# A two-layer transformer block on one core: the second normalisation, its turn and its gate product set into the steps of the first attention

## The chip, the cores and the metric

The kernel runs on one core of a Trainium2 chip. The metric is the device time of one execution in microseconds, the median of several runs; before the change it is 575.24 us (three runs, 574.62 to 575.43). Less is better.

## What is computed

The input `x` has 8 sequences of 256 tokens of 128 features. Four sublayers follow one another, each with a residual: a linear attention of 16 heads, a routed feed-forward layer that picks tokens per expert, a softmax attention of 16 heads, and a feed-forward layer with shared and routed experts. The change touches the end of the first sublayer and the beginning of the second; cut to that, the reference is

```
x = x + L0_attn(layernorm(x))            # running sums S += k v, z += k; out = (S q) / max(z q, 1e-6)
n = layernorm(x)
gate = softmax(n @ w_gate + b_gate)      # 8 experts
mask = the two largest of each token     # ties: the first expert
route = gate * mask / (sum over the 8 sequences + 1e-6) * 8
ids = for each expert and sequence, the 128 tokens with the largest route
x = x + scatter(gelu(n[ids] @ W1 + b1) @ W2 + b2)
x = x + L1_attn(layernorm(x))            # its weights are multiplied together first ("made" products)
x = x + L1_ffn(layernorm(x))
```

All values are fp32.

## The kernel before

Tokens lie on the 128 partitions: `X[:, k, :]` is chunk k, 128 tokens by 128 features. There are 16 chunks, two to a sequence (b = k // 2; c = k % 2 is the half). Every engine has its own hand-written program; semaphores alone order them, and each engine executes strictly in its written order.

**First attention.** `chunks` walks steps p = 0 to 21 on every engine. A stage with lag l handles chunk p - l in step p, and the stages of one step run in the order of the list. For one chunk: VectorE normalises (`apply1`, L664), TensorE turns the tokens (L1045), ScalarE copies them out (L428), TensorE projects to queries, keys and values (`project1`, L1052), ScalarE makes exponentials (L433 to L440), VectorE the features (`features`, L673), POOL the key-value products (`key_values`, L334), TensorE the running sums over the tokens (`states`, L1069 for the first half of a sequence, L1071 for the second, which is preceded by `carry`, L1081). VectorE multiplies by the queries (L679), sums (L686, L687), clamps and inverts the denominator (L693, L698), divides (L703). TensorE turns the output (L1036), ScalarE copies it (L422), TensorE projects it (L1059), VectorE adds the residual (`residual1`, L709) and takes statistics (L619). The running sums use PSUM banks 0 to 2 for first halves and 3 to 5 for second halves; bank 6 holds turned tokens and outputs, bank 7 the projection. In passing, ScalarE and POOL cut later weights in two parts (L445, L342), and POOL once folds weights (`fold_out`, L349 to L353).

**Moments.** Before the steps, `moments_all(1)` takes mean and variance of the 16 chunks in two parts (4 chunks, 12 chunks; `PARTS`); POOL raises the variance to -0.5 (`root`, L323). After the steps `moments_all(2)` does the same for the second normalisation. Then, in a loop of its own (`sequences`), each sequence is normalised on VectorE (`apply1b`, L727), turned on TensorE (L1093), copied twice by ScalarE (L455, L456), multiplied by the gate weights (L1101) and copied again (L460).

**Gate and ranking.** VectorE works 24 small operations in a row, each waiting for the one before (L750 to L767), with one exponential on ScalarE; TensorE turns the route (L1150); VectorE ranks in sixteen rounds (L773, L774) and marks the chosen tokens (L775, L776). Beside it TensorE runs the hidden products (L1111, `hidden0`), the keys and values of the folded weights (L1121, `keys_values`) and the made products (L1133, `multiplied`); ScalarE does the GELUs (L470) and copies the made products (L485, L486), POOL subtracts their high parts (L365) and fills a table of biases `b2b` (L372, L374). Then the chosen tokens are spread (L1165) and multiplied out (L1173, L1174), and the second attention begins.

A product of fp32 operands shows as two rows in the trace, a turn as one.

## Time and profile before

| | |
|---|---|
| median of three runs | 575.24 us |
| the profiled execution | 574.81 us |
| its span, first to last instruction | 573.0 us |
| TensorE busy, share of the span | 516.2 us, 90% |
| VectorE | 410.5 us, 72% |
| ScalarE | 267.6 us, 47% |
| POOL (GpSimd) | 175.2 us, 31% |
| mean granted TensorE clock, of full speed | 0.961 |

All times below are microseconds from the first instruction of the profiled execution. PE is TensorE, DVE VectorE, ACT ScalarE, POOL GpSimd. The chain of waits follows the run back from its last instruction, at each step to what released it. A timeline row gives start, duration, engine, line, operation, output<-input, shapes and count, and in brackets the idle time before it with what ended it.

### The profile page before, as it was taken

The numbers are of one execution on the slowest core, as the hardware profiler recorded it, in microseconds if no ns is written. First come the engines' busy times: TensorE is split into PE (matmuls) and PEld (weight loads), VectorE is DVE, ScalarE is ACT, GpSimd is POOL, SyncE is SP. The second block draws the span as 40 slices with busy tenths as digits, with TensorE's granted clock in tenths as the row PEclk, the third lists the DMA queues.
The fourth block names the chain that finished last, engine by engine and source line by source line (L and its number), as shares of the span: only waits on it lengthen the run. The fifth ranks groups of instructions, "written<-read, shape, count | busy, mean of one in ns | idle before, by whom it ended". The sixth has DMA issues, their size and how long they took to land.

```text
span 573.0 us, 9742 instructions
## 1 busy us (share of the span) xinstructions
PE 516.2 (90%) x3250; PEld 439.5 (77%) x3250; DVE 410.5 (72%) x1095; ACT 267.6 (47%) x669; POOL 175.2 (31%) x253
## 2 busy tenths in 40 slices
PE   1898894996699999999999999999999998999994
PEld 0455552974489899899899899898899887889784
DVE  4599988487347677586677676676777875698773
ACT  1333330585256556566566566466566654213120
POOL 3556653135012122121121121211121211446555
PEclk9999998597699999999999999999999999999998
DMA  6410000000000000000000000000000000000000
GB/s 171 156 28 26 15 25 0 1 1 0 1 1 0 2 2 1 1 2 2 0 2 2 1 1 2 1 1 1 2 2 1 1 1 1 2 19 10 10 18 19
DMA packets 7055, 7.61 MB, mean 13 GB/s; under 512 B 1888, under 2 KB 5920, under 8 KB 7008
## 3 DMA queue, kind: packets, MB, share of 16 engines
q1 hardware_dynamic: 7008, 7.01, 4.0%
q8 instruction: 27, 0.44, 0.3%
q14 instruction: 20, 0.16, 0.1%
HBM read 5.96 MB, written 1.05 MB: 12 GB/s over the span
## 4 chain that ended last, share of the span: by engine, by line
PE 70%; DVE 19%; issue 5%; POOL 3%; ACT 2%; DMA 1%; SPq 0%; POOLq 0%; DVEq 0%; ACTq 0%
PE PS L1260 13%; PE PS L264 13%; PE PS L265 11%; PE PS L266 11%; PE PS L1216 5%; PE PS L1218 3%; PE PS L1081 2%; PE PS L1071 2%; DVE mid L679 2%; PE PS L1173 1%; DVE rank L774 1%; PE PS L1229 1%; PE PS L1052 1%; DVE top L773 1%; DVE early L897 1%
## 5 line engine op out<-in xcount | busy, mean ns | idle before, releaser
L390 POOL TENSOR_SCALAR_AFFINE_SELECT pT<-pT 128x256 f32<-128x256 f32 x128 | 49.0, 406 | 227.7 <-ACT pT L526 227.7
L538 ACT CAST q_hi<-PS 1x128 fp32r<-1x128 f32 x256 | 66.1, 258 | 100.7 <-PE PS L1229 98.4
L1260 PE MATMUL PS<-U,pT 128*128 128x129 f32 x768 | 96.3, 275 | 0.2 <-DVE X L845 0.2
L1260 PEld LDWEIGHTS PS<-U,pT 128*128 128x128 f32 x768 | 91.5, 193 | 0.4 <-issue 0.4
L845 DVE SCALAR_TENSOR_TENSOR X<-PS,rden,X 128x128 f32<-128x128 f32 x256 | 78.0, 346 | 4.7 <-DVE rden L839 0.2
L817 DVE TENSOR_TENSOR q_lo<-PS,q_hi 128x512 fp32r<-128x512 f32 x64 | 44.3, 692 | 41.3 <-ACT q_hi L517 40.7
L828 DVE TENSOR_REDUCE negm<-PS 128x2 f32<-128x512 f32 x64 | 44.3, 693 | 38.6 <-PE PS L1218 38.5
L526 ACT ACTIVATE pT<-PS 128x768 f32<-128x768 f32 x64 | 51.9, 812 | 24.4 <-PE PS L266 24.1
L1216 PE MATMUL PS<-x_hi,q_hi 128*128 128x256 f32 (+1 forms) x256 | 47.7, 298 | 0.0
L264 PE MATMUL PS<-q_lo,x_hi 128*128 128x512 f32 (+1 forms) x128 | 44.0, 344 | 0.5 <-ACT q_hi L538 0.5
L266 PE MATMUL PS<-q_hi,x_hi 128*128 128x512 f32 (+1 forms) x128 | 43.4, 339 | 0.0
L265 PE MATMUL PS<-q_hi,x_lo 128*128 128x512 f32 (+1 forms) x128 | 43.3, 339 | 0.0
L323 POOL TENSOR_TENSOR rstd<-veps,neghalf 128x2 f32<-128x2 f32 (+2 forms) x20 | 17.8, 888 | 80.4 <-DVE veps L645 63.5
L334 POOL TENSOR_TENSOR early<-mid,early 128x1152 f32<-128x1152 f32 x16 | 35.1, 2191 | 22.2 <-DVE early L673 22.2
L1216 PEld LDWEIGHTS PS<-x_hi,q_hi 128*128 128x128 f32 x256 | 39.4, 193 | 1.5 <-issue 1.5
L517 ACT CAST q_hi<-PS 128x512 fp32r<-128x512 f32 x64 | 37.7, 589 | 5.7 <-PE PS L266 4.3
L549 ACT COPY U<-PS 128x512 f32<-128x512 f32 x64 | 37.6, 588 | 3.8 <-PE PS L266 2.5
L264 PE MATMUL PS<-x_lo,A_hi 128*128 128x256 f32 x128 | 37.1, 290 | 1.2 <-DVE x_lo L803 1.0
L264 PE MATMUL PS<-wlo,q_hi 128*128 128x512 f32 (+1 forms) x96 | 34.1, 355 | 3.1 <-DVE early L987 2.9
L265 PE MATMUL PS<-x_hi,A_lo 128*128 128x256 f32 x128 | 36.8, 287 | 0.0
L266 PE MATMUL PS<-x_hi,A_hi 128*128 128x256 f32 x128 | 36.6, 286 | 0.0
L1218 PE MATMUL PS<-maskneg,identb 128*128 128x256 bf16 x128 | 36.3, 283 | 0.0
(205 smaller groups left out, 1205.2 us busy)
## 6 DMA issues: line engine op xcount, KB each, us to landing
U<-in_wraw SPq DMA_DIRECT2D x4, 512.0 KB, 5.5
wstage<-in_wcut SPq DMA_DIRECT2D x16, 104.0 KB, 1.9
X<-in_x SPq DMA_DIRECT2D x4, 256.0 KB, 4.1
out<-X SPq DMA_DIRECT2D x8, 128.0 KB, 1.9
expand<-in_c_expand SPq DMA_DIRECT2D x1, 256.0 KB, 3.3
wqkv<-in_wqkv SPq DMA_DIRECT2D x1, 192.0 KB, 3.3
w1a<-in_w SPq DMA_DIRECT2D x1, 128.0 KB, 2.7
w2a<-in_w SPq DMA_DIRECT2D x1, 128.0 KB, 2.4
```

The lines of the kernel that those rows point to most:

```text
L264: pe.matmul(dst, w[0], m[1], start=start, stop=False, skip_group_check=skip)
L265: pe.matmul(dst, w[1], m[0], start=False, stop=False, skip_group_check=skip)
L266: return pe.matmul(dst, w[0], m[0], start=False, stop=stop, skip_group_check=skip)
L390: last = pool.affine_select(out=blk, in_=blk, compare_op=ALU.is_ge, fill=0.0, base=0, pattern=[[0, 2], [1, 128]], channel_multiplier=-1)
L526: act.activation(pT[:, i % 2, :], PSf[:, 3 * 512:3 * 512 + 3 * S], ACT.Exp).then_inc(s["a_exp"], 1)
L538: last = act.copy(q_hi[0:1, k % RING, h, 128 * c:128 * c + 128], PS[row:row + 1, 1, 0:128])
L817: v.tensor_tensor(q_lo[:, k % RING], PS[:, 0, :].rearrange("p (h t) -> p h t", h=2), q_hi[:, k % RING].bitcast(F32), ALU.subtract).then_in ...
L828: v.tensor_reduce(negm[:, k % 2, 1, :, 0], PS[:, 1, :].rearrange("p (h t) -> p h t", h=2), AX_X, ALU.max, negate=True)
L845: last = v.scalar_tensor_tensor(out=Xb[:, b, c, :], in0=Y[:, h, c, 0:D], scalar=rden[:, k % 2, h, c, :], in1=Xb[:, b, c, :], op0=ALU.mult, ...
L1216: pe.matmul(PS[:, bank, keys * h:keys * h + keys], q_hi[:, r, h, 128 * c:128 * c + 128], x2_hi[:, b, 0:keys], start=(h == 0), stop=False, ...
L1218: last = pe.matmul(PS[:, bank, 0:2 * keys].rearrange("p (h t) -> p h t", h=2)[:, :, 128 * c:128 * c + 128], identb[:], maskneg[:, None, :] ...
L1260: last = pe.matmul(Y[:, h, c, :], pT[:, k % 2, o:o + 128], u129[:, p // 2 % RING, kt, 2 * (p % 2) + h, :], start=(kt == 0), stop=(kt == c))
```

## The change

- **First moments in three parts** of 2, 4 and 10 chunks, and the input loaded in three transfers of those sizes rather than four equal ones. The third part is taken inside step 1, behind the normalisation of chunk 1.
- **Second normalisation in the steps.** VectorE aggregates each chunk one step after its statistics (`aggregate1`, lag 7). POOL makes the factor and the shift for each sequence (`root1`, lag 7, four operations with waits between them). ScalarE normalises, with factor and shift as scale and bias (`apply1b`, lag 8, two activations per sequence). TensorE turns into the last quarter of banks 1 and 2 (`turn1`, lag 9), ScalarE copies once into a tensor of its own (`turned1`, lag 9), TensorE multiplies by the gate weights into the last quarter of bank 4 (`logits1`, lag 10), where all 16 chunks stay until the gate reads them. `chunks` now has 26 steps. `states` of first halves from chunk 8 on waits until `turned1` has left banks 1 and 2.
- **Table load.** ScalarE runs one exponential on a constant before the steps.
- **Shorter gate.** The two largest are found on the scores less their maximum rather than on the softmax, and the exponential is only waited for afterwards; 22 operations remain, and the route leaves in two halves.
- **Order of products.** First part of the keys inside the steps (`first_keys`), then its second part, five hidden products, the turn of the route, the other three hidden products, and all made products behind them. ScalarE's GELUs stand accordingly, all eight ahead of the made products. POOL fills `b2b` as soon as the route is there, ahead of all its subtractions. Several PSUM banks are renamed.

```diff
-PARTS = (slice(0, 4), slice(4, NT))
+PARTS = (slice(0, 2), slice(2, 6), slice(6, NT))
...
-            for p in range(NT + 6):
+            for p in range(NT + 10):
...
+        LG = PS[:, 4, 3 * D:4 * D].rearrange("p (n e) -> p n e", n=NT)
...
-            for n in range(4):
-                sp.dma_start(X[:, 4 * n:4 * n + 4, :], x_in[:, 4 * n:4 * n + 4, :]).then_inc(s[f"ld_x{n}"], 16)
+            for n, T in enumerate(PARTS):
+                sp.dma_start(X[:, T, :], x_in[:, T, :]).then_inc(s[f"ld_x{n}"], 16)
...
+            def root1(k, c, b):
+
+                if c == 0:
+                    return
+                T = slice(k - 1, k + 1)
+                pool.wait_ge(s["s1_mv"], k + 1)
+                pool.tensor_scalar(veps[:, T], mv[:, T, 1], LN_EPS, None, ALU.add).then_inc(s["s1_rs2"], 1)
+                pool.tensor_scalar(shift[:, T], mv[:, T, 0], -1.0, None, ALU.mult).then_inc(s["s1_rs2"], 1)
+                pool.wait_ge(s["s1_rs2"], 3 * b + 2)
+                pool.tensor_tensor(rstd[:, T], veps[:, T], neghalf[:, T], ALU.pow).then_inc(s["s1_rs2"], 1)
+                pool.wait_ge(s["s1_rs2"], 3 * b + 3)
+                pool.tensor_tensor(shift[:, T], shift[:, T], rstd[:, T], ALU.mult).then_inc(s["s1_sh"], 1)
+
+            chunks(pool, ((2, key_values), (2, cut_low), (2, fold_out), (7, root1)))
...
-            pool.wait_ge(s["s3_h"], B)
+            pool.wait_ge(s["s2_rt"], C)
             pool.memset(b2b, 0.0).then_inc(s["s3_b2"], 1)
...
+            act.activation(warm[:], ones[0:1, 0:1], ACT.Exp)
+            def apply1b(k, c, b):
+
+                if c == 0:
+                    return
+                act.wait_ge(s["s1_sh"], b + 1)
+                if b >= 1:
+                    act.wait_ge(s["s1_x1T"], b)
+                for j in range(C):
+                    n = C * b + j
+                    last = act.activation(x1n[:, j, :], X[:, n, :], ACT.Identity, bias=shift[:, n:n + 1], scale=rstd[:, n:n + 1])
+                last.then_inc(s["s1_xn1"], 1)
+
+            def turned1(k, c, b):
+
+                if c == 0:
+                    return
                 act.wait_ge(s["s1_x1T"], b + 1)
...
+                act.copy(x1T[:, b, :].rearrange("p (c t) -> p c t", c=C), PS[:, 1:3, 3 * D:4 * D]).then_inc(s["s1_x1s"], 1)
+
+            chunks(act, ((1, turned_tokens), (5, turned_output), (1, exponentials), (2, cut_high), (8, apply1b), (9, turned1)))
...
+            for i in range(B):
+                gelu(i)
             made_high(0)
...
+            moments1(0)
+            moments1(1)
...
+                if k == 1:
+                    moments1(2)
...
+            chunks(v, ((4, times_queries), (4, sums), (7, aggregate1), (6, statistics1), (0, apply1), (4, guard), (2, features), (4, attention),
+                       (5, residual1)))
...
+            link(v.scalar_tensor_tensor(out=gc[:], in0=ga[:], scalar=0.0, in1=descb, op0=ALU.is_equal, op1=ALU.mult))
+            link(v.tensor_reduce(gs[:], gc[:], AX_X, ALU.max))
+            link(v.tensor_tensor(gc[:], gc[:], over(gs), ALU.is_equal))
...
+                if c == 0 and k >= 8:
+                    pe.wait_ge(s["s1_x1s"], k // 2 - 3)
...
+            def turn1(k, c, b):
+
+                if c == 0:
+                    return
                 pe.wait_ge(s["s1_xn1"], b + 1)
...
+                pe.wait_ge(s["s1_mul"], min(2 * b + 7, NT))
+                if b >= 1:
+                    pe.wait_ge(s["s1_x1s"], b)
+                for j in range(C):
+                    last = pe.transpose(PS[:, 1 + j, 3 * D:4 * D], x1n[:, j, :], ident[:])
...
+            def logits1(k, c, b):
+
+                if c == 0:
+                    return
+                pe.wait_ge(s["s1_x1s"], b + 1)
+                pe.wait_ge(s["s1_mul"], min(2 * b + 8, NT))
+                for j in range(C):
+                    last = pe.matmul(LG[:, C * b + j, :], x1T[:, b, 128 * j:128 * j + 128], wg0[:], start=True, stop=True)
...
+            chunks(pe, ((5, turn_output), (1, turn_tokens), (3, states), (5, project_output), (1, project1), (10, logits1), (2, carry), (9, turn1),
+                        (6, first_keys)))
...
             keys_values(1)
-            hidden0(0)
-            hidden0(1)
-            multiplied(0)
-            multiplied(1)
+            for i in range(5):
+                hidden0(i)
+
+            for c in range(C):
+                pe.wait_ge(s["s2_rt"], c + 1)
+                last = pe.transpose(PS[0:B * E, 2, 128 * c:128 * c + 128], route[:, c, :, :].rearrange("p b e -> p (b e)"), ident[:])
+            last.then_inc(s["s2_rT"], 1)
+
+            for i in range(5, B):
+                hidden0(i)
+            multiplied(0)
+            multiplied(1)
```

TensorE's program in the middle of the first attention, two steps, before:

```order
L1071 MATMUL PS<-early,causal 128x384 x3
L1059 MATMUL PS<-wo,oT 128x128
L1052 MATMUL PS<-wqkv,xT 128x384
L1036 MATMUL PS<-ident,o 128x128
L1045 MATMUL PS<-ident,xn 128x128
L1069 MATMUL PS<-early,causal 128x384 x3
L1059 MATMUL PS<-wo,oT 128x128
L1052 MATMUL PS<-wqkv,xT 128x384
L1081 MATMUL PS<-early,ones 128x384 x3
```

and after, where `x1n` bears the name of the tensor it lies in, `kvT`, and the lines have moved (L1080 is the old L1071, L1078 the old L1069, L1066 the old L1059, L1059 the old L1052, L1090 the old L1081):

```order
L1080 MATMUL PS<-early,causal 128x384 x3
L1066 MATMUL PS<-wo,oT 128x128
L1059 MATMUL PS<-wqkv,xT 128x384
L1104 MATMUL PS<-ident,kvT 128x128 x2
L1043 MATMUL PS<-ident,o 128x128
L1052 MATMUL PS<-ident,xn 128x128
L1078 MATMUL PS<-early,causal 128x384 x3
L1066 MATMUL PS<-wo,oT 128x128
L1059 MATMUL PS<-wqkv,xT 128x384
L1114 MATMUL PS<-wg,x1T 128x8 x2
L1090 MATMUL PS<-early,ones 128x384 x3
```

The turn (L1104) has come in behind the projection of one step, the gate product (L1114) between projection and carry of the next.

TensorE's program from the last gate product to the made products, before:

```order
L1101 MATMUL PS<-wg,oT 128x8 x2
L1121 MATMUL PS<-wdt,U 128x128 x8
L1111 MATMUL PS<-mid,w1a 128x256 x4
L1133 MATMUL PS<-kvT,U 128x128 x8
L1150 MATMUL PS<-ident,route 64x128 x2
L1121 MATMUL PS<-wdt,U 128x128 x8
L1111 MATMUL PS<-mid,w1a 128x256 x2
```

and after, from the last output product (L1124 is the old L1121, L1144 the old L1111, L1169 the old L1150, L1156 the old L1133):

```order
L1066 MATMUL PS<-wo,oT 128x128
L1104 MATMUL PS<-ident,kvT 128x128 x2
L1114 MATMUL PS<-wg,x1T 128x8 x2
L1124 MATMUL PS<-wdt,U 128x128 x4
L1104 MATMUL PS<-ident,kvT 128x128 x2
L1114 MATMUL PS<-wg,x1T 128x8 x2
L1104 MATMUL PS<-ident,kvT 128x128 x2
L1114 MATMUL PS<-wg,x1T 128x8 x2
L1124 MATMUL PS<-wdt,U 128x128 x4
L1144 MATMUL PS<-x1T,w1a 128x256 x10
L1169 MATMUL PS<-ident,route 64x128 x2
L1144 MATMUL PS<-x1T,w1a 128x256 x6
```

Three turns and gate products are left behind the last output product, with half of the keys among them, and the turn of the route now stands behind ten hidden matrix products (five sequences) rather than four, with no made product ahead of it.

POOL's program round the weight fold, before:

```order
L342 TENSOR_TENSOR wlo<-wstage,whi 128x208
L349 COPY fold<-wdt 128x1
L350 COPY fold<-U 128x8
L352 TENSOR_TENSOR wdt<-wdt,fold 128x128
L353 TENSOR_TENSOR U<-U,fold 128x1024
L334 TENSOR_TENSOR early<-mid,early 128x1152
```

and after (L338 is the old L334, the key-value product):

```order
L357 TENSOR_TENSOR U<-U,fold 128x1024
L367 TENSOR_SCALAR veps<-mv 128x2
L368 TENSOR_SCALAR shift<-mv 128x2
L370 TENSOR_TENSOR rstd<-veps,neghalf 128x2
L372 TENSOR_TENSOR shift<-shift,rstd 128x2
L338 TENSOR_TENSOR early<-mid,early 128x1152
```

The four operations of `root1` have come in ahead of the next key-value product; in the other steps they stand behind the cut of the weights instead.

## Rows read from the trace of the kernel before

**Rows 1.** Chain of waits, 0 to 160 us: start, duration, what.

```profile
3.15 4.85 DMA X<-in_x
...
15.72 2.20 POOL early L334
...
43.86 0.29 DVE X L709
...
47.86 0.88 PE PS L1052 x2
...
53.10 0.29 DVE X L709
...
97.17 0.30 DVE X L709
...
110.77 0.30 DVE gate L750
...
118.74 0.43 PE PS L1150 x2
...
135.13 2.70 DVE selb L775
...
139.24 0.60 PE PS L1165 x2
```

**Rows 2.** Timeline of the start, VectorE, POOL and TensorE; the columns are described above.

```profile
6.11 2.78 DVE L619 BATCH_NORM_STATS2 stats<-X 128x6 f32<-128x128 f32 x12 [0.26 <-DMA X<-in_x]
8.93 0.90 DVE L632 BATCH_NORM_AGGREGATE mv<-stats 128x2 f32<-128x6 f32 x12
10.12 2.30 POOL L323 TENSOR_TENSOR rstd<-veps,neghalf 128x12 f32<-128x12 f32 x1 [3.09 <-DVE veps L635]
17.96 3.14 PE L1069 MATMUL PS<-early,causal 128*128 128x384 f32 x6 [0.41 <-POOL early L334]
```

**Rows 3.** Timeline of the pair with the weight fold, 53 to 58 us.

```profile
53.30 1.35 DVE L679 TENSOR_TENSOR mid<-PS,early 128x1152 f32<-128x1152 f32 x1
...
54.41 2.20 PE L1069 MATMUL PS<-early,causal 128*128 128x384 f32 x6 [0.39 <-POOL early L334]
54.54 0.35 ACT L445 CAST whi<-wstage 128x208 fp32r<-128x208 f32 x1
...
55.54 0.19 POOL L349 COPY fold<-wdt 128x1 f32<-128x1 f32 x1
...
56.29 2.01 POOL L353 TENSOR_TENSOR U<-U,fold 128x1024 f32<-128x1024 f32 x1
...
56.46 1.87 DVE L693 TENSOR_SCALAR den<-den 128x16 f32<-128x16 f32 x1
```

**Rows 4.** Timeline, single rows for prices: a copy, a power, a gate product.

```profile
105.61 0.37 ACT L455 COPY xT<-PS 128x256 f32<-128x256 f32 x1 [0.42 <-PE PS L1093]
...
145.22 0.69 POOL L323 TENSOR_TENSOR rstd<-veps,neghalf 128x2 f32<-128x2 f32 x1 [6.03 <-DVE veps L645]
...
216.12 0.51 PE L1290 MATMUL PS<-wg,xT 128*128 128x10 f32 x4
216.48 0.48 PE L1216 MATMUL PS<-x_hi,q_hi 128*128 128x256 f32 x2
```

**Rows 5.** Timeline of gate and ranking, TensorE, ScalarE and POOL.

```profile
110.38 3.76 PE L1121 MATMUL PS<-wdt,U 128*128 128x128 f32 x16
...
115.80 1.28 ACT L470 ACT_TABLE_LOAD   x1 [1.03 <-PE PS L1111]
117.10 1.57 ACT L470 ACTIVATE early<-PS,b1a 128x256 f32<-128x256 f32 x4
...
136.42 2.52 POOL L365 TENSOR_TENSOR N_lo<-made,N_hi 128x512 fp32r<-128x512 f32 x2
```

**Rows 6.** Busy time by stretch: stretch and length, then PE, PEld, DVE, ACT, POOL, granted clock.

```profile
95.00:100.00 5.00, 1.25 (x3) 0.69 (x3) 3.31 (x25) 0.27 (x1) 1.51 (x2) 0.50 0.00 0
100.00:115.00 15.00, 14.71 (x67) 13.87 (x68) 7.70 (x28) 7.97 (x27) 1.76 (x1) 0.50 0.00 1
```

More of the change, by code:

```diff
@@ L375, in _ @@
                                ALU.mult).then_inc(s["s3_b2"], 1)
-            for i in range(6, 8):
+            for i in range(8):
                 made_low(i)
@@ L653, in normalised @@
                 return last
-            moments_all(1)
+            moments1(0)
+            moments1(1)
             def apply1(k, c, b):
-                if isinstance(k, int) and k in (0, PARTS[1].start):
-                    v.wait_ge(s["s1_rs"], 1 + k // PARTS[1].start)
+                for part, T in enumerate(PARTS):
+                    if k == T.start:
+                        v.wait_ge(s["s1_rs"], 1 + part)
                 if from_(k, 2):
@@ L713, in statistics1, with aggregate1 @@
                 statistics(k).then_inc(s["s1_stat"], 1)
[L715 to L730 removed]
+            def aggregate1(k, c, b):
+                v.wait_ge(s["s1_stat"], k + 1)
+                v.bn_aggr(mv[:, k, :], stats[:, k, :]).then_inc(s["s1_mv"], 1)
+            chunks(v, ((4, times_queries), (4, sums), (7, aggregate1), (6, statistics1), (0, apply1), (4, guard), (2, features), (4, attention),
+                       (5, residual1)))
             link, _ = chain(v, "s2_vec")
[L734 removed]
+            v.wait_ge(s["s1_lg"], B)
             v.wait_ge(s["ld_w1"], 16 * 12)
@@ L740, in _ @@
             descb = desc[:, None, :].broadcast_to(wideE)
[L742 to L750 removed]
+            link(v.tensor_tensor(gate[:], LG, bg0[:, None, :].broadcast_to(wideE), ALU.add))
@@ L1120, in keys_values, with first_keys, hidden0 @@
                     o = 128 * (4 * (i % 2) + t)
-                    last = pe.matmul(PS[:, 6 + i % 2, 128 * t:128 * t + 128], w[:, o:o + 128], wdt[:], start=True, stop=True)
+                    last = pe.matmul(PS[:, 7 - i % 2, 128 * t:128 * t + 128], w[:, o:o + 128], wdt[:], start=True, stop=True)
                 last.then_inc(s["m_kv"], 1)
+            def first_keys(k, c, b):
+                if k != NT - 1:
+                    return
+                pe.wait_ge(s["ld_w2"], 16 * 5)
+                pe.wait_ge(s["m_fold"], 2)
+                pe.wait_ge(s["s1_phi"], NT)
+                keys_values(0)
+            chunks(pe, ((5, turn_output), (1, turn_tokens), (3, states), (5, project_output), (1, project1), (10, logits1), (2, carry), (9, turn1),
+                        (6, first_keys)))
+            def hidden0(b):
+                if b >= 2:
+                    pe.wait_ge(s["s3_g"], b - 1)
+                for half in range(2):
+                    last = pe.matmul(PS[:, b % 2, S * half:S * half + S], w1a[:, half, :], x1T[:, b, :], start=True, stop=True)
+                last.then_inc(s["s3_h"], 1)
             def multiplied(i):
```

165 lines of the change are left out of this document (51 added, 114 removed).

## The prediction

> **What bounds the kernel now.** I read the chain of waits first, then the timeline round its links, then the windows with TensorE's granted clock. The chain [rows 1] cuts the run in three. Up to the last residual at 97.17 the sixteen chunks of the first attention go by in pairs of steps. From 97.17 to 139.24, the first product of the chosen tokens (L1165), it is one serial line: normalise, turn and gate product of eight sequences (to 110.77), the gate's short VectorE operations (to the turn of the route at 118.74), the sixteen rounds of the ranking (to 135.13), two comparisons. After 139.24 comes the second attention, then the feed-forward; the edits there only rename PSUM banks. So I sum up to 139.24 and carry the difference to the end.
>
> One pair takes 9.24 us (residual at 43.86 to residual at 53.10). Its chain: VectorE multiplies, sums and ends with the features; TensorE then runs L1052 (47.86), the carry L1081 and L1071 one behind the other, then the output product that releases the next residual [rows 1]. What is put between L1052 and L1071, or ahead of L1052 by more than its slack, lengthens the pair; what is put elsewhere does not.
>
> **1. The start: 1.2 us gained.** The first key-value product on POOL begins at 15.72 [rows 1] behind the first features, which wait for ScalarE: table load, copy, exponential. After, the table is loaded before any data, and the first two chunks no longer wait for statistics of fourteen others. Next to be late is POOL itself: its third power now stands ahead of that product. The third load ends about where the fourth did, at 8.00 (3.15 + 4.85 [rows 1]), since the bytes are the same; ten statistics at 2.78/12, ten aggregates at 0.90/12 and the small addition end near 11.4; a power of ten columns out of twelve at 2.30 is 2.0, so 13.4 [rows 2]. That is 2.3 earlier. But the first products run at half the later pace: L1069 took 3.14 for six rows at 17.96, 2.20 at 54.41 [rows 2, 3]. The faster pace came only behind TensorE's first longer run of products, and that run now begins earlier by less than the job does; I give back 1.1, which is half of about 2 us more at the slow pace. Bounds 0.2 to 2.3.
>
> **2. The pairs: 2.7 us lost.** Aggregation on VectorE adds 0.90/12 = 0.075 a chunk [rows 2]; only the odd step of a pair is on the chain, so 0.08 a pair. The gate product (L1114) stands between L1059 and L1090, the old L1052 and L1081: the same kind of product took 0.36 from its start to its successor's at the fast clock (216.12; busy 0.51 [rows 4]). The third cost is a new wait. L1078, the old L1069, overwrites banks 1 and 2, and from chunk 8 on it waits until ScalarE has copied the turned tokens out of them. Before, it waited only for POOL and began at 54.41, 1.11 after the multiply at 53.30. ScalarE's queue holds the copy behind the weight cast of 0.35 at 54.54, so it begins by 54.89 and takes 0.37 [rows 3, 4]: 55.26, 0.85 later. Of that L1052 can swallow some: a pair earlier L1069 began at 45.17 and ended 2.20 later, at 47.37, then came the output product, and L1052 began at 47.86 on the features. I count 0.42 of slack, so 0.43 shows. A pair then costs 0.08 + 0.36 + 0.43 = 0.87. Two pairs pay that; the two before the first turn pay 0.08 each; the pair with the weight fold pays only the 0.36, because its features stand behind POOL anyway; the last pays 0.41, its carry waits for VectorE. Sum 0.16 + 0.36 + 1.74 + 0.41 = 2.7. The two normalising activations on ScalarE, and the turn (L1104), lie in gaps: ScalarE waits for the next turned tokens there, and TensorE for the copy above. If that cover went, they would cost about 0.75 and 0.25 a pair.
>
> POOL's four new operations a sequence have no row of their own. A copy of one column took 0.19, a power of two columns 0.69 [rows 3, 4]: so 1.3 to 2.8 with all four at one end or the other, and I take 1.5, as three are small. They start 2.24 after the multiply, where the fold's first copy stood (55.54), and the next L338 is due some 1.5 later: cover, just. Queued behind them on POOL are the next key-value product and the next cut; behind the activation that waits for them on ScalarE is everything it does for the next step.
>
> Can they hold VectorE? The clamp L693 took 1.87 where POOL's L353 ran for 2.01 beside it [rows 3], so it can be held. If it met the power of 0.69 from its start in each of five pairs, 3.4 would be lost; that is the upper bound. By place it comes about 0.1 before the power's end, and L1052 waits longer elsewhere, so I take nothing. GPSIMD Engine Reference, section Key points, in the Trainium skill says that POOL shares its SBUF interfaces with VectorE and that a VectorE operation in a two-port mode or with two SBUF inputs contends: it speaks against putting these operations beside the clamp, and the trace agrees with it; taken in each pair it would give the upper bound.
>
> **3. From the last residual to the turn of the route: 6.5 us gained.** Before, 97.17 to 118.74 is 21.57 [rows 1]. After, the last residual lies at 97.17 - 1.2 + 2.7 = 98.65, and two sequences are still to turn. I take the clock at 1.2 GHz, as granted from 100 to 115 [rows 6], because TensorE is nearly idle round the last residual, as it was from 95 to 100. In TensorE's order: turn of sequence 5 (0.5), ScalarE's copy (0.4), its gate product (0.7, twice 0.36), the four products of `first_keys` (half of sixteen rows in 3.76: 1.85 [rows 5]), turn of sequence 6 (0.5): 102.6. The last sequence's own small chain (statistics, aggregate, four POOL operations) ends by 101 and hides behind that. Then ScalarE's copy (0.4), its two activations (0.75, two of 0.37), the last turn (0.65), copy (0.4) and gate product (1.0): 105.8. The gate begins 5.0 us earlier than at 110.77.
>
> The gate itself: 7.97 before (110.77 to 118.74). Of 24 operations 22 remain, and the hop to ScalarE's exponential and back is off the line; at 0.3 each that is 6.65, so the route is ready at 112.45. But its turn stands on TensorE behind five hidden products, and those behind GELU: second half of the keys (1.85), first hidden product (1.7), table load 1.28, three GELUs at 1.57/2 each, one more hidden product (0.9, the faster clock back by then): 105.5 + 8.1 = 113.7 [rows 5]. TensorE is last by 1.3, and the shorter gate is worth nothing. So 113.75, 15.1 after the residual.
>
> ScalarE: Activation LUTs, section What ACT_TABLE_LOAD costs, in the Trainium skill gives 1283 ns and a drain of 1380 ns, 2.66 us a switch. Here the load began at 115.80 and GELU at 117.10 [rows 5], so the trace shows the first part alone; by the page the turn, and the end, would come 1.4 later.
>
> **4. After the ranking: 2.5 us gained.** The sixteen rounds stay as they are, 16.39 from the turn to L775. L775 and L776 then took 4.11 together (135.13 to 139.24), because POOL ran its table of biases and two subtractions of 1.26 (136.42) beside them [rows 1, 5]. After, the biases are done early. The GELUs now come first and the eight made products behind them, paced by POOL's 1.26 each; counted from 113.75 they end near 131.3, about one operation after L775's start at 130.15. I take 1.6: one POOL operation of 1.26 and two comparisons of less than 0.2, as nothing holds them then. Bounds: 0.4 (POOL done) and 4.1 (two in a row, as before).
>
> **Sum.** L1165's place: 139.24 - 1.2 + 2.7 - 6.5 - 2.5 = 131.75, 7.5 us earlier. The profiled execution took 574.81 (span 573.0), so 567.3; the median of the runs lies 0.4 higher, which I halve: 567.5.
>
> **Rivals.** (a) The clock stays at 2.4 GHz through the tail, because turns and gate products now fill it. Then point 3's rows halve: first keys, second keys and first hidden product give back about 3.6: 563.9. For it: more TensorE work between 90 and 100. Against: the granted 0.50 held to 115 although TensorE was busy [rows 6]. (b) The change moves work but does not hide it. Eight sequences took 97.17 to 110.77, 1.7 each. If each of five pairs pays that whole, the loop costs 8.5 instead of 2.7: 573.1. For it: every engine of the pair is in one chain. Against: only TensorE's 0.36 and the copy are on it. (c) Slower: POOL becomes the pair's bound. Its four operations stand ahead of the next key-value product, which the old L1071 needs. They cost nothing up to some 2.2 us (1.5 of gap and 0.6 of slack), then 1 us a pair for each us more, five pairs. The whole gain is gone at 3.7 us, 0.9 us an operation; at 4.2 us the time is 577.5. Against: 0.19 and 0.69 in the rows.
>
> **How the numbers follow.** The forecast, with its own spread of 565 to 570 (terms 1, 2 and 4 at their bounds, not all at once), gets 0.67; (a) 0.13; (b) 0.12; (c) 0.05; what I have not thought of 0.03. The range runs from (a) nearly to (b): 563.5 to 572.0. A measurement of this kernel can tell about 0.2% from no change, 1.2 us. (b) straddles that line: faster 0.88, same 0.06, slower 0.06.
>
> **What would show it.** The first L338 near 13.4 to 14.5. Pairs of 10.1 us from the third on, L1078 released by ScalarE's copy rather than POOL. Granted clock 0.50 round 100 to 108. The route's turn L1169 released by TensorE's own queue, not by the route, near 113.7. The two comparisons under 2 us. It would be wrong if L1080 waits for POOL, if the clock does not fall, if the clamp is held in each pair, or if the comparisons again meet a row of POOL's subtractions.

## The result, and the profile after

The changed kernel takes 569.23 us (median of four runs, 568.0 to 570.8) against 574.93 of the kernel before on the same chip: ratio 0.9898, interval 0.9873 to 0.9922. That is 5.7 us less; 7.5 were forecast, to 567.5. The profiled execution took 569.79, its span 568.1. Cut at the places that the prediction named, the two spans compare so (us):

| stretch | before | after | difference | predicted |
|---|---|---|---|---|
| start to the multiply of chunk 1 | 25.77 | 25.59 | -0.18 | -1.2 |
| to the last residual | 71.40 | 74.21 | +2.81 | +2.7 |
| to the turn of the route | 21.57 | 15.48 | -6.09 | -6.5 |
| to the first comparison | 16.39 | 16.33 | -0.06 | 0 |
| to the spread | 4.11 | 2.42 | -1.69 | -2.5 |
| to the end of the span | 433.76 | 434.07 | +0.31 | 0 |
| sum | | | -4.90 | -7.5 |

Start of the changed kernel, timeline (start, duration, engine, line, operation, shapes, and in brackets the idle time before with what ended it); it answers to [rows 2]:

```profile
8.47 2.03 DVE L635 BATCH_NORM_STATS2 stats<-X 128x6 f32<-128x128 f32 x10 [0.36 <-DMA X<-in_x]
...
11.60 2.00 POOL L327 TENSOR_TENSOR rstd<-veps,neghalf 128x10 f32<-128x10 f32 x1 [2.86 <-DVE veps L649]
13.56 2.18 POOL L338 TENSOR_TENSOR early<-mid,early 128x1152 f32<-128x1152 f32 x1
15.80 4.21 PE L1078 MATMUL PS<-early,causal 128*128 128x384 f32 x6 [0.81 <-POOL early L338]
...
25.59 1.36 DVE L697 TENSOR_TENSOR mid<-PS,early 128x1152 f32<-128x1152 f32 x1 [1.34 <-PE PS L1080]
```

The first key-value product is 2.16 us earlier than before (15.72); 2.3 had been worked out. But the first running sums behind it take 4.21 where they took 3.14 [rows 2], and the multiply of chunk 1 is 0.18 earlier only.

One pair of steps and the weight fold, timeline of the changed kernel; it answers to [rows 3]:

```profile
56.23 1.99 DVE L680 TENSOR_SCALAR xn<-X,mv,rstd 128x128 f32<-128x128 f32 x1
56.24 1.90 POOL L357 TENSOR_TENSOR U<-U,fold 128x1024 f32<-128x1024 f32 x1
...
64.72 1.35 DVE L697 TENSOR_TENSOR mid<-PS,early 128x1152 f32<-128x1152 f32 x1
...
66.21 0.36 ACT L478 COPY x1T<-PS 128x256 f32<-128x256 f32 x1
...
66.72 2.17 PE L1078 MATMUL PS<-early,causal 128*128 128x384 f32 x6 [1.16 <-ACT x1T L478]
...
69.60 0.51 PE L1114 MATMUL PS<-wg,x1T 128*128 128x8 f32 x4
...
69.96 2.18 PE L1090 MATMUL PS<-early,ones 128*128 128x384 f32 x6
```

The running sums L1078 wait for ScalarE's copy, 2.00 behind the multiply where it was 1.11, and the gate product puts 0.36 between its start and the carry's. The bracket of L1078 is the row to look for: its releaser has changed from POOL to ScalarE.

The tail, timeline of the changed kernel:

```profile
99.80 0.29 DVE L727 TENSOR_TENSOR X<-X,PS 128x128 f32<-128x128 f32 x1 [1.41 <-PE PS L1066]
...
107.54 0.29 DVE L749 TENSOR_TENSOR gate<-PS,bg 128x128 f32<-128x128 f32 x1 [6.91 <-PE PS L1114]
...
110.06 1.28 ACT L485 ACT_TABLE_LOAD   x1
111.35 1.57 ACT L485 ACTIVATE early<-PS,b1a 128x256 f32<-128x256 f32 x4
...
113.61 0.36 DVE L773 SCALAR_TENSOR_TENSOR route<-gate,dsum 128x64 f32<-128x64 f32 x2
...
115.28 0.38 PE L1169 MATMUL PS<-ident,route 128*64 128x128 f32 x2
...
128.64 5.10 POOL L380 TENSOR_TENSOR N_lo<-made,N_hi 128x512 fp32r<-128x512 f32 x4
...
131.61 1.01 DVE L782 TENSOR_SCALAR selb<-rank 64x256 bf16<-64x256 f32 x1
...
132.54 1.34 DVE L783 TENSOR_SCALAR self<-rank 64x256 f32<-64x256 f32 x1
...
134.03 0.58 PE L1187 MATMUL PS<-selb,expand 64*128 64x256 bf16 x2 [3.03 <-DVE self L783]
```

The route is ready at 113.97, but its turn has no releaser in brackets: TensorE came to it out of its own queue, 1.3 later. And the two comparisons again run beside POOL's subtractions. Busy time and granted clock (the sixth number behind the length) of the same stretches as [rows 6]:

```profile
95.00:100.00 5.00, 2.49 (x11) 1.76 (x11) 3.49 (x12) 0.93 (x3) 1.35 (x4) 0.68 0.00 0
100.00:105.00 5.00, 4.08 (x18) 3.49 (x17) 0.60 (x4) 2.10 (x6) 1.35 (x4) 0.50 0.00 0
105.00:110.00 5.00, 4.54 (x19) 4.01 (x19) 2.22 (x8) 1.93 (x5) 0.00 (x0) 0.50 0.02 5
110.00:115.00 5.00, 4.41 (x18) 3.18 (x17) 3.59 (x15) 4.46 (x10) 0.91 (x1) 0.95 0.00 0
```

### The profile page after: what moved, and what is told of

It is laid out like the page before. It is cut to its first block, busy times and chain, and to the rows that moved or that the text cites. A ratio compares the mean times of both kernels' runs of the same rounds, so it can differ in the third digit from the quotient of the medians.

```text
span 568.1 us, 9705 instructions
## 1 busy us (share of the span) xinstructions
PE 514.2 (91%) x3250; PEld 437.9 (77%) x3250; DVE 403.6 (71%) x1076; ACT 270.4 (48%) x670; POOL 183.3 (32%) x284
## 3 DMA queue, kind: packets, MB, share of 16 engines
HBM read 5.96 MB, written 1.05 MB: 12 GB/s over the span
## 4 chain that ended last, share of the span: by engine, by line
PE 73%; DVE 16%; issue 4%; ACT 2%; POOL 2%; DMA 1%; SPq 0%; POOLq 0%; DVEq 0%; ACTq 0%
PE PS L1282 13%; PE PS L266 13%; PE PS L268 11%; PE PS L267 11%; PE PS L1238 5%; PE PS L1090 3%; PE PS L1080 3%; PE PS L1240 3%; PE PS L1078 2%; PE PS L1195 1%; PE PS L1059 1%; DVE rank L781 1%; PE PS L1251 1%; DVE top L780 1%; DVE mid L697 1%
## 5 line engine op out<-in xcount | busy, mean ns | idle before, releaser
L338 POOL TENSOR_TENSOR early<-mid,early 128x1152 f32<-128x1152 f32 x16 | 35.1, 2192 | 11.5 <-DVE early L691 11.5
L327 POOL TENSOR_TENSOR rstd<-veps,neghalf 128x2 f32<-128x2 f32 (+2 forms) x19 | 14.9, 782 | 71.7 <-DVE veps L659 63.5
```

## The experiments

All are edits of the changed kernel; where lines are added, those behind them count a few higher. Executions of one kernel differ by 1.4 to 6.3 us here, so a run is judged first by the instants of its trace, then by its ratio to the kernel before on the same chip. Each trace is of one execution. Of the runs with one edit only route early and tail filled have intervals that do not overlap the change's.

| run | median us | ratio to before | interval |
|---|---|---|---|
| the change | 569.23 | 0.9898 | 0.9873 to 0.9922 |
| two parts | 568.99 | 0.9879 | 0.9857 to 0.9902 |
| warm start | 568.65 | 0.9889 | 0.9863 to 0.9915 |
| copy first | 568.06 | 0.9870 | 0.9846 to 0.9893 |
| gate product early | 569.56 | 0.9893 | 0.9871 to 0.9916 |
| fold early | 567.34 | 0.9848 | 0.9816 to 0.9881 |
| route early | 566.08 | 0.9845 | 0.9823 to 0.9866 |
| longer gate | 570.71 | 0.9914 | 0.9892 to 0.9936 |
| POOL held | 568.09 | 0.9883 | 0.9857 to 0.9909 |
| tail filled | 563.57 | 0.9814 | 0.9783 to 0.9845 |
| all fills | 561.65 | 0.9752 | 0.9720 to 0.9784 |
| combined | 560.16 | 0.9725 | 0.9690 to 0.9760 |
| combined, mended | 557.77 | 0.9666 | 0.9637 to 0.9694 |

### The start

```diff
-PARTS = (slice(0, 2), slice(2, 6), slice(6, NT))
+PARTS = (slice(0, 4), slice(4, NT))
...
-                if k == 1:
-                    moments1(2)
```

> The changed kernel, with the start as it was before: four equal loads, first moments in parts of 4 and 12 chunks, both ahead of the steps. The table load stays early. In the changed kernel's trace the first key-value product began 2.16 us earlier (13.56 against 15.72), but the multiply of chunk 1 only about 0.2 us earlier, because TensorE ran at half its later pace until about 21.5. Theory A (the start gave nothing back because TensorE's slow pace lasted longer): the first key-value product starts near 15 to 15.7, TensorE's fast pace comes near 20, and the multiply of chunk 1 is within 0.4 us of the changed kernel's 25.59; the time is within 0.4 us of the changed kernel's 569.2. Theory B (the start is worth what the prediction said, and something else ate it later): multiply of chunk 1 at 26.8 or later, time 570.4 to 571.5.

With the old start the first key-value product began at 14.37, earlier than expected: the early table load alone brought 1.35 of the 2.16. The running sums took 4.21 again, and the multiply of chunk 1 came at 25.59, the same as with the new start. Theory A, by this pair of profiles. One pair is not quite enough: the change and seven of the runs below (copy first, gate product early, fold early, route early, longer gate, POOL held, tail filled) share the changed start to the letter, and their multiply of chunk 1 came at 24.38 to 25.77, with 25.1 in the middle. What differs is when TensorE's rows get twice as fast: the third projection, behind the running sums, took 1.49 in the change and 0.81 in three of the others. So the new start is worth 0 to 1.4 us against before's single 25.77, and the old one falls inside that.

```diff
             pe.wait_ge(s["ones"], 1)
+            for _ in range(20):
+                pe.matmul(PS[:, 5, 3 * D:4 * D], ones[:], ones[:], start=True, stop=True)
```

> The changed kernel, with twenty idle products of 128x128 on a constant, on TensorE alone, ahead of its first turn; nothing reads them. Theory A (TensorE's first rows run at half pace because it had done nothing before, and that ate the start's gain): the first running sums take about 2.1 us rather than 4.21, the multiply of chunk 1 comes at 22.5 to 23 rather than 25.59, and the time falls by 2.5 to 3.1 us, to 566.1 to 566.7. Theory B (the pace rises at its own time, whatever TensorE does before): rows as before, time 569.2 within 0.4; if the idle products run past 9.2 us they delay the first turn, and it is slower by that, up to 1.5.

Timeline of TensorE in this run:

```profile
1.13 6.93 PE L1095 MATMUL PS<-ones 128*128 128x128 f32 x40 [1.13 <-POOL ones L317]
...
9.75 0.91 PE L1059 MATMUL PS<-wqkv,xT 128*128 128x384 f32 x2 [0.35 <-ACT xT L440]
...
15.59 4.09 PE L1078 MATMUL PS<-early,causal 128*128 128x384 f32 x6 [2.02 <-POOL early L338]
```

Half of theory A: the first projection took 0.91 instead of 1.65, so earlier products do buy the faster pace. But the granted clock then stood at 0.50 from 12.6 to 19.3, TensorE waited 2.02 us for POOL in that stretch, and the running sums took 4.09. The multiply of chunk 1 came at 24.34, not at 22.5 to 23, and the median is only 0.6 us lower, where 2.5 to 3.1 were expected. The 2.1 us were only reached when the gaps between the first products were filled too. Timeline of the run with all fills (below):

```profile
15.65 2.20 PE L1080 MATMUL PS<-early,causal 128*128 128x384 f32 x6 [0.44 <-POOL early L338]
...
22.51 1.36 DVE L697 TENSOR_TENSOR mid<-PS,early 128x1152 f32<-128x1152 f32 x1 [0.58 <-PE PS L1082]
```

### The pairs

```diff
-chunks(act, ((1, turned_tokens), (5, turned_output), (1, exponentials), (2, cut_high), (8, apply1b), (9, turned1)))
+chunks(act, ((1, turned_tokens), (5, turned_output), (9, turned1), (1, exponentials), (2, cut_high), (8, apply1b)))
```

> The changed kernel, with ScalarE's copy of the turned tokens placed ahead of the exponentials and the weight cast of its step rather than behind them. Theory A (the running sums L1078 wait for that copy, and 0.35 to 0.43 us of the wait shows in a pair): L1078 starts about 0.7 to 1.0 us earlier behind the multiply (1.1 to 1.3 rather than 2.0), a pair takes 9.65 to 9.75 rather than 10.05, and the time falls by 1.2 to 2.0 us. Theory B (the wait is swallowed by slack, the loss of the pairs lies elsewhere, with the aggregates, POOL or the gate product): pairs of 10.0 us, time within 0.3; if the exponentials come late instead, the features wait for them and pairs get longer.

```diff
-chunks(pe, (..., (3, states), (5, project_output), (1, project1), (10, logits1), (2, carry), (9, turn1),
+chunks(pe, (..., (3, states), (10, logits1), (5, project_output), (1, project1), (2, carry), (9, turn1),
```

> As the run with the copy first, and the gate product (L1114) placed on TensorE ahead of the output product of its step, where TensorE then waits for the features, rather than between projection and carry. Theory A (its 0.36 us is on the chain only because of where it stands): pairs of 9.3 to 9.4 us, nearly the 9.24 of before, and 1.3 to 1.6 us less than the run with the copy first alone. Theory B (TensorE has no free place, any product in the loop is paid): pairs as in the run with the copy first, time the same within 0.3.

From odd multiply to odd multiply, us, in order of the chunks:

| | early pairs | fold's pair | next two pairs | last pair |
|---|---|---|---|---|
| before | 9.24 | 10.94 | 9.24 | 8.81 |
| the change | 9.31 | 11.47 | 10.05 | 9.29 |
| copy first | 9.31 | 12.03 | 9.77 | 9.34 |
| gate product early too | 9.31 | 13.62 | 9.39 | 9.33 |

Theory A holds for the two pairs behind the fold in both runs (9.77 is just above its 9.65 to 9.75): the wait for the copy shows with 0.28, the gate product with 0.38, and 0.15 is left of the 0.81. The running sums start 1.17 behind the multiply (65.92 behind 64.75) instead of 2.00. Yet the loop as a whole gains nothing, which neither theory said: from the multiply of chunk 1 to that of chunk 15 it takes 68.57 and 69.40, against 68.51 in the change. The fold's pair takes back what the others give. Timeline of the run with both edits:

```profile
58.97 0.22 POOL L367 TENSOR_SCALAR veps<-mv 128x2 f32<-128x2 f32 x1
...
60.54 2.19 POOL L338 TENSOR_TENSOR early<-mid,early 128x1152 f32<-128x1152 f32 x1
...
60.98 1.83 DVE L680 TENSOR_SCALAR xn<-X,mv,rstd 128x128 f32<-128x128 f32 x1
...
62.78 3.81 PE L1080 MATMUL PS<-early,causal 128*128 128x384 f32 x6 [2.21 <-POOL early L338]
```

POOL's four new operations take 58.97 to 60.54 ahead of the key-value product, TensorE waits 2.21 for it, and the granted clock is 0.61 in the mean of 62 to 65: the sums take 3.81 rather than 2.10. So the prediction's rival (c), POOL as the bound, is real in this one pair as soon as the others get faster. With the copy first alone TensorE waited 1.77 for POOL at this place, and the clock stayed at 1.00.

```diff
-                if k != NT // 2:
+                if k != NT // 4:
```

> The run with copy first and gate product early, and POOL's weight fold four chunks earlier, in a step that has none of the four new POOL operations yet. In the run without this the pairs were down to 9.39 us, but the pair with the fold took 13.62 rather than 11.47, with the granted clock at 0.50 from about 63 to 66, and the time was no better. Theory A (there POOL is late, because fold and new operations stand one behind the other ahead of the next key-value product, TensorE waits 2.2 us for it, and the clock falls behind that wait): the fold's pair costs 10.9 to 11.2 at its new place, as in the kernel before; the pairs from 53 on 9.3 to 9.5; no clock below 1.00 from 22 to 95; the last residual near 97.5 to 98.3, and 1.5 to 2.5 us less than the changed kernel. Theory B (the fold costs as much wherever it stands): 13 us at its new place, time 569 to 570.

Neither theory whole. The pairs from 55 on are 9.40; but the fold's pair takes 12.66 at its new place, without one new POOL operation near it. So the loop takes 68.54 from chunk 1 to chunk 15, as in the change, and the last residual at 98.47 against 99.80 is almost all an earlier start of this execution (24.38 against 25.59). The median lies 1.9 us below the change's, with overlapping intervals. At the new place the features wait for the held normalisation, and then:

```profile
38.96 1.00 PE L1059 MATMUL PS<-wqkv,xT 128*128 128x384 f32 x2 [2.00 <-DVE early L691]
...
39.76 3.72 PE L1090 MATMUL PS<-early,ones 128*128 128x384 f32 x6
```

TensorE idles 2.00 before the projection, and the next carry takes 3.72, with the clock at 0.50 from 39.6. So the clock falls there without POOL's new work. That the idle stretch alone does it is not shown by this. In the kernel before, TensorE idled 1.97 at the same place, and the clock stayed at 1.00:

```profile
58.81 0.88 PE L1052 MATMUL PS<-wqkv,xT 128*128 128x384 f32 x2 [1.97 <-DVE early L673]
```

### The tail

```diff
-            for i in range(5):
+            for i in range(4):
                 hidden0(i)
...
-            for i in range(5, B):
+            for i in range(4, B):
```

> The changed kernel, with the turn of the route on TensorE behind four hidden products rather than five. In the changed kernel the gate began at 107.54, the route was ready at 113.97, and its turn came at 115.28. Theory A (TensorE's queue, behind GELU, is last there, and the shorter gate is worth nothing as it stands): the turn comes 6.4 to 6.6 us behind the gate's start rather than 7.74, and the ranking 1.1 to 1.3 us earlier; the GELUs stay where they are. Of that 0 to 1.2 us reach the end, since POOL's subtractions, which hold the two comparisons, do not move. Theory B (the route itself is last, or the turn waits for something else): 7.7 us behind the gate's start, as before.

```diff
             link(v.reciprocal(dsum[:], dsum[:]))
+            for _ in range(5):
+                link(v.tensor_scalar(dsum[:], dsum[:], 1.0, None, ALU.mult))
```

> The changed kernel, with five more small operations in a row in the gate (each multiplies the 128x16 sums by one, about 0.21 us with its wait, 1.05 in all). Theory A (the turn of the route is held by TensorE's queue, not by the route): the turn comes 7.7 to 7.9 us behind the gate's start, as without them, and the time is the same within 0.3. Theory B (the gate's length is on the chain): 8.7 to 8.8 us behind the gate's start, and 1.0 us slower.

First the timeline with four hidden products ahead of the turn, then with the longer gate:

```profile
112.50 0.36 DVE L773 SCALAR_TENSOR_TENSOR route<-gate,dsum 128x64 f32<-128x64 f32 x2
112.97 0.38 PE L1169 MATMUL PS<-ident,route 128*64 128x128 f32 x2
```

```profile
113.55 0.36 DVE L775 SCALAR_TENSOR_TENSOR route<-gate,dsum 128x64 f32<-128x64 f32 x2
...
114.59 0.38 PE L1171 MATMUL PS<-ident,route 128*64 128x128 f32 x2
```

Theory A in both. One hidden product less and the turn follows the route at once, 6.54 behind the gate's start instead of 7.74. The median is 3.2 us lower, where 0 to 1.2 were expected: in this execution the two comparisons, too, met less of POOL's subtractions and took 0.98 to the spread rather than 2.42, and its start was 0.4 earlier. With 1.05 more of gate the route is ready at 113.91 and TensorE still comes to the turn later, at 114.59. That is 8.15 behind the gate's start, not the 7.7 to 7.9 expected; the half clock lasted longer in this execution, and two other runs in which it did so (warm start, gate product early) have 8.35 and 8.27 with the short gate. The median is 1.5 us above the change's, not the same within 0.3; the intervals overlap, so the times decide nothing, and the reading rests on the trace. So as the change has it, the shorter gate is worth nothing. Behind four hidden products the route (112.86) and TensorE's queue (112.97) come to the turn together, so a longer gate should show there; no run has both edits.

```diff
-            for i in range(8):
+            for i in range(6):
                 made_low(i)
+            pool.wait_ge(s["s2_sel"], 1)
+            for i in range(6, 8):
+                made_low(i)
```

> The changed kernel, where POOL makes the last two of its eight subtractions only behind the two comparisons that mark the chosen tokens. In the changed kernel the comparisons took 2.42 us from the first's start to the spread (131.61 to 134.03), each ending as a subtraction of POOL ended. Theory A (VectorE is held while POOL subtracts): 0.5 to 0.7 us from the first comparison to the spread, the spread 1.7 to 1.9 us earlier; the two late subtractions may then hold the first VectorE operation behind the spread, for at most 1.3 us, so 0.5 to 1.9 us reach the end. Theory B (the comparisons are slow by themselves, a two-byte output or a first use): 2.4 us as before, and the end later by what the subtractions are late.

```profile
130.50 0.28 DVE L785 TENSOR_SCALAR selb<-rank 64x256 bf16<-64x256 f32 x1
130.71 0.28 DVE L786 TENSOR_SCALAR self<-rank 64x256 f32<-64x256 f32 x1
131.07 2.49 POOL L380 TENSOR_TENSOR N_lo<-made,N_hi 128x512 fp32r<-128x512 f32 x2 [1.05 <-DVE self L786]
...
131.82 0.69 DVE L795 TENSOR_TENSOR mid<-PS,early 128x512 f32<-128x512 f32 x1 [0.84 <-PE PS L1190]
```

Theory A: 0.63 from the first comparison to the spread instead of 2.42, and VectorE's next operation is not held by the late subtractions (0.69, as in the change). The median's gain of 1 us lies inside the intervals.

Whether the comparisons are held at all differs between executions. In four runs without this edit (warm start, gate product early, longer gate, tail filled) they took 0.63 to 0.66 to the spread. In these the clock had fallen to 0.50 earlier, between 122 and 128, the made products came later, and the comparisons met a gap of 0.3 to 0.8 between two of POOL's subtractions. In the warm start POOL subtracted up to 130.50 and again from 131.30:

```profile
130.51 0.28 DVE L782 TENSOR_SCALAR selb<-rank 64x256 bf16<-64x256 f32 x1
...
130.72 0.28 DVE L783 TENSOR_SCALAR self<-rank 64x256 f32<-64x256 f32 x1
```

That rules out theory B a second time, and it means that the edit saves its 1.8 us only in executions like the change's.

```diff
+            def fill(k, c, b):
+                bank, n = {9: (7, 6), 10: (7, 1), 12: (6, 1), 14: (6, 1)}.get(k, (7, 0))
...
+                for _ in range(n):
+                    pe.matmul(PS[:, bank, 3 * D:4 * D], ones[:], ones[:], start=True, stop=True)
```

> The changed kernel, with eleven idle products of 128x128 on a constant in TensorE's gaps round the last residual (six behind the fifth gate product, two behind the last turned output, three ahead of the last three gate products); nothing reads them. In the changed kernel TensorE did nothing from 96.2 to 98.16, and the granted clock went to 0.50 at about 96.8 and stayed there until about 110. Theory A (that gap is why the clock fell, and the slow clock is what the tail costs): the granted clock stays at 1.00 through 95 to 110, the gate begins 5.1 to 5.4 us behind the last residual rather than 7.74, and the ranking starts 3 to 4 us earlier: 565.2 to 566.5. Theory B (the clock falls for another reason, or a little later all the same): granted 0.50 from 100 on as before, time within 0.5, or up to 1.5 slower where the idle products run at half pace in front of the last turned output.

The table says in which step and bank how many idle products stand; two more follow the last turned output. Busy time by stretch in this run, to set beside the four lines of the change above:

```profile
95.00:100.00 5.00, 4.22 (x33) 3.77 (x34) 3.39 (x14) 1.43 (x4) 1.73 (x6) 1.00 0.00 0
100.00:105.00 5.00, 4.36 (x34) 3.86 (x33) 1.03 (x4) 2.19 (x7) 0.96 (x3) 1.00 0.02 5
105.00:110.00 5.00, 3.65 (x17) 2.57 (x15) 4.49 (x18) 4.45 (x10) 0.00 (x0) 1.00 0.00 0
```

Theory A. The granted clock stays at 1.00, the gate begins 5.25 behind the last residual (103.86 behind 98.61) instead of 7.74, and from residual to turn it takes 12.25 instead of 15.48. This is rival (a) made by hand: it was priced at 3.6, and 3.2 came. The clock fell later instead, between the made products (0.50 from 122.5 to 132.5). The median, 563.57, is lower than expected; the comparisons were not held in the profiled execution, as told above.

### All of it together

```diff
+            for _ in range(26):
+                pe.matmul(PS[:, 5, 3 * D:4 * D], ones[:], ones[:], start=True, stop=True)
...
             for i in range(2, 8):
                 multiplied(i)
+                idle(3)
```

> The run with idle products in the tail, with more of them: 26 ahead of the first turn, five and eight in the gaps of steps 2 and 3, three behind each made product and each pair of key products, three or four behind spread, outputs and turn of the first sequence; nothing reads them. Theory A (the slow clock, and TensorE's slow first stretch, follow its gaps): the first running sums take 2.1 us, the multiply of chunk 1 comes near 22.5 to 23.5 rather than 24.8 to 25.8, the granted clock stays at 1.00 to 134, and the time is 2 to 4 us below the run with the tail's fill alone (563.6): 559.5 to 561.5. Theory B (only the tail's gap counted, the others are hidden behind POOL and the loads): within 0.7 of it; idle products that stand in the way cost up to 1.5.

Theory A at the start (22.51) and, within 0.2 us, in the time; but the clock still fell, to 0.50 from about 101.7 to 105.1, behind a stretch whose longest idle piece is 0.55, and TensorE reached the spread at 129.03, 3.2 behind the comparisons, since idle products stood in its queue.

The edits of copy first, gate product early, fold early, route early and POOL held, on top of all fills; two of their lines stand for them:

```diff
-                if k != NT // 2:
+                if k != NT // 4:
...
-            for i in range(5):
+            for i in range(4):
```

> All edits of the runs that paid at their place, in one kernel: idle products at start, tail and between the made products; copy first and gate product early; the fold four chunks earlier; the route's turn behind four hidden products; POOL's last two subtractions behind the comparisons. If they add up: 1.5 to 2.5 (pairs and fold) and 0.5 to 1.2 (route's turn) and 0 to 1.2 (subtractions) below the run with all idle products. If what one saves is waited for by another: within 1 us of it.

They did not add up: 0.9725 against 0.9752, overlapping. The trace, which is of the slowest of the six executions (563.31; the fastest took 558.05), names two losses. The fold's pair took 12.66 with a granted 0.79 from 36 to 44, and the spread came 3.8 behind the comparisons, for the made products took 1.95 each, 0.87 of it idle products.

```diff
-                idle(3)
+                idle(1 if i < 7 else 0)
...
+                if k == 2:
+                    pe.wait_ge(s["s1_mul"], 4)
+                for _ in range(6 if k == 2 else 0):
+                    pe.matmul(PS[:, 5, 3 * D:4 * D], ones[:], ones[:], start=True, stop=True)
```

> The combined run, mended at two places where its trace shows a loss. Between the made products stands one idle product rather than three, and none behind the last (in the combined run the made products took 1.95 us each, 0.87 of it idle products, so that TensorE reached the spread at 129.68, 3.8 us behind the comparisons at 125.9). And six idle products stand in TensorE's gap of 2.0 us in the step with the weight fold, behind which the granted clock had fallen to 0.50 from 38.3 to 41. Theory A (both losses are of that size): the spread within 0.7 us behind the comparisons, the fold's pair at 10.9 to 11.2 rather than 12.66 and no clock below 1.00 there, and 4 to 5.5 us less than the combined run's 560.2: 554.5 to 556.5. Theory B: fewer idle products let the clock fall between the made products, which then come as late as before: 558 to 560.

Timeline of TensorE in the fold's pair, then the row of the granted clock over the whole span (40 equal slices, tenths of full speed), of this run and, below it, of the change:

```profile
35.75 1.50 PE L1075 MATMUL PS<-ones 128*128 128x128 f32 x12
37.91 0.88 PE L1064 MATMUL PS<-wqkv,xT 128*128 128x384 f32 x2 [0.66 <-DVE early L694]
38.63 2.10 PE L1099 MATMUL PS<-early,ones 128*128 128x384 f32 x6
```

```profile
PEclk9999999999999999999999999999999999999998
```

```profile
PEclk9999999696699999999999999999999999999998
```

Theory A at both places: the fold's pair took 10.97, the spread stood at 124.98, 0.14 behind the second comparison, and the clock did not fall anywhere in the first 160 us of this execution. Here the loop does gain: 66.83 from chunk 1 to chunk 15, against 68.51 in the change. By ratio the gain over the combined run is 3.4 us, where 4 to 5.5 were expected; the median, 557.77, lies between the two theories. With 557.77 us and a ratio of 0.9666 this version beats both kernels. The stretch from spread to end took 429.12, 5.0 less than in the change, where the second attention begins at the half clock (the last two slices marked 6).

## Why the prediction was right, and where it was not

**1. The start: 1.2 forecast, 0.2 in the profile, 0 to 1.4 over the runs.** The first key-value product came at 13.56 (forecast 13.4). The step that failed is "that run now begins earlier by less than the job does; I give back 1.1". I gave back half of the gain, and in the profile nearly all of it went, 1.98 of 2.16: the faster pace came no earlier than before. Before, it came about 2 us into the running sums, near 20; after, more than 4.2 us into them, past 20. With TensorE kept busy ahead of them, in all fills, the same rows took 2.20. Why the pace rises when it does is not shown. My lower bound, 0.2, is what the profile shows; over the eight executions of this start the middle is 0.7.

**2. The pairs: 2.7 forecast, 2.8 measured.** Mechanism and place were right: L1078 released by ScalarE's copy, pairs of 10.05 (forecast 10.1). The terms: 0.28 for the copy (forecast 0.43), 0.38 for the gate product (0.36), 0.15 left for aggregates and the rest (0.08); the fold's pair 0.53 (0.36). The power did not hold the clamp: L711 took 0.16 to 0.17 in every step, beside the power too. Beside the fold the normalisation L680 was held instead, 1.99. Rival (b), 1.7 a pair, is out; rival (c) is out for the change, but came up in the fold's pair as soon as the copy stood first.

**3. Residual to turn: 6.5 forecast, 6.1 measured.** The clock stood at 0.50 as taken from [rows 6]. The gate began 7.74 behind the residual where I had 7.15, as three pieces were longer at the half clock: the first gate product took 0.88 to its successor where I had 0.7, the turn of sequence 6 took 0.67 to its copy where I had 0.5, and that copy with the two activations took 1.31 to the last turn where I had 1.15. From there to the turn of the route it was 7.74 where I had 7.95. The claim that the shorter gate is worth nothing was shown by the traces of two runs. The table load took 1.28 at 110.06, and GELU ran at 111.35: the drain of 1380 ns that the Trainium skill gives (ScalarE: Activation LUTs, section What ACT_TABLE_LOAD costs) does not show here either.

**4. After the ranking: 2.5 forecast, 1.7 measured.** The failed step is "they end near 131.3". POOL's first subtraction began at 120.92, and between the second (to 123.42) and the third (126.06) it waited 2.65 for the keys' and the next made products, so the last ended at 133.7 and held both comparisons, not one. That is the step; "less than 0.2" for a free comparison was low too, it takes 0.28. POOL held back ended the hold, which agrees with the shared interface that the Trainium skill names (GPSIMD Engine Reference, section Key points): 0.28 each beside an idle POOL, 1.01 and 1.34 beside a busy one. There is luck in the number: where the comparisons met a gap of POOL, as in four other runs, the same place would have gained 3.5.

The four misses sum to 2.6 us with the 0.3 behind the spread. The sign, the order of the terms and the range were right; the point was 1.7 us low, because the two uncertain gains, 1 and 4, were taken near their middle and came out lower.

## What to carry to other kernels

When work moves into a loop, look for the one instruction in the chain whose releaser changes, and for what its place in the queue costs; here two changes of place give back 0.66 of 0.81 us in a pair. Before counting such a gain, look where TensorE will then be idle: in the tail and at the fold the half clock came in or behind idle stretches of about 2 us, and at the fold it cost more than the two edits saved. Eleven idle products in the tail were worth 3.2 us at their place, more than any single move at its own, and six at the fold let the moves pay; twenty at the start alone bought little, and those that stood in front of something due cost time.

## What the runs showed of the hardware

- TensorE's first rows run at half pace though the profile grants 1.00: 4.21 us for six rows at 15.80, 2.10 for the like at 23.45. Where the pace rose differed between executions of the same start: in the run with the longer gate inside the first running sums (3.89 us at 16.21), in the change only behind the next projection (1.49 us at 19.80, where 0.81 is the later figure).
- Where the granted clock falls is not settled. In the change it fell at about 96.8, in an idle stretch of 1.99; with that stretch filled it did not. At the fold it fell with 2.00 and 2.21 idle, not with 0.66 or 1.77, but the kernel before idled 1.97 there without a fall, and with all fills it fell at about 101.7 without any long idle piece.
- Subtractions on POOL hold VectorE's TENSOR_SCALAR operations on SBUF: the comparisons (0.28 becomes 1.01 and 1.34) and a normalisation (0.33 becomes 1.99), which ends 0.1 us behind POOL's operation. They do not hold the maxima and replacements of the ranking (0.42 and 0.40 throughout), nor a product with one input in PSUM (0.69 in either case). POOL's key-value product of 2.19 does the same: beside it a normalisation took 1.83, but a sum (L704, 0.29) and the statistics (0.26) went on.
